# Values read back in longer runs, another order of the first fill, and half of the penalties ahead of the second half's turns

## What was changed

The values are stored to DRAM with the position outermost and the sample innermost (`v_d` is now [group, 16, 88, 128]), so that a partition of the load reads one run of 4 KB (8 samples of one position of one block). The load is two transfers of 88 partitions instead of eight of 11. For that the 88 rows of a group are ordered by block first and sample second, where they were ordered by sample first (`gspread`), and the 176 keys of a sample by position instead of odd and even positions apart (`kT`, `key_i`, the copy of the turned keys, which now reads every eighth number of PSUM in its innermost step).

`QUERIES` has tiles 2 and 3 behind tile 31 instead of ahead of tile 24. ACT's pieces of the first group stand behind the query of tile 0 instead of tile 3. POOL issues the fetch of the old blocks of group 2 right behind the first gather of written blocks, and no longer behind the first store.

On PE the two penalty products of half 0 of a pair stand in the odd slot before, ahead of the second half's turns; those of half 1 stay ahead of the scores. The wait for the exponentials goes with each.

```diff
@@ layout
-    v_d = nc.dram_tensor("values_by_group", [NG, ROWS * BLOCK, KVD], f32, kind="Internal").ap()
+    v_d = nc.dram_tensor("values_by_group", [NG, BLOCK, ROWS, KVD], f32, kind="Internal").ap()
-        turned = room[:, 0:2 * BLOCK * ROWS].rearrange("p (i f c o w) -> p i f c o w", i=2, f=GB, c=2, w=W)
+        turned = room[:, 0:2 * BLOCK * ROWS].rearrange("p (i f o w) -> p i f o w", i=2, f=GB, w=W)
-        vg = [half[0:HK, :].rearrange("p (f c d) -> p f c d", f=GB, c=2)
+        vg = [half[0:HK, :].rearrange("p (c f d) -> p c f d", f=GB, c=2)
-        gspread = sb("gspread", [128, 2, GB, W])
+        gspread = sb("gspread", [128, 2, W, GB])
@@ setup
-        QUERIES = list(range(8, 24)) + list(range(4)) + list(range(24, NT)) + list(range(4, 8))
+        QUERIES = list(range(8, 24)) + list(range(2)) + list(range(24, NT)) + list(range(2, 8))
-                        put(v.tensor_scalar(gspread[:, j, f, :], rd[:, j, :], in_group[:, f:f + 1], None, ALU.mult))
+                        put(v.tensor_scalar(gspread[:, j, :, f], rd[:, j, :], in_group[:, f:f + 1], None, ALU.mult))
@@ DVE, copy_keys
-                        c, o = int(kind[1]) % 2, 4 * (int(kind[1]) // 2)
-                        v.tensor_copy(kT[n % 2][:, :, c, o:o + 4, :].rearrange("p f o w -> p o f w"),
-                                      ps_m[bank][:, 0:4 * ROWS].rearrange("p (o f w) -> p o f w", o=4, w=W)).then_inc(s_empty[bank], 1)
+                        o = 4 * int(kind[1])
+                        v.tensor_copy(kT[n % 2][:, :, o:o + 4, :].rearrange("p f o w -> p o f w"),
+                                      ps_m[bank][:, 0:4 * ROWS].rearrange("p (o w f) -> p o f w", o=4, w=W)).then_inc(s_empty[bank], 1)
@@ POOL
-            make(pool.iota(key_i[:, :], pattern=[[1, 2], [2, HB], [BLOCK, W]], base=0, channel_multiplier=0))
+            make(pool.iota(key_i[:, :], pattern=[[1, BLOCK], [BLOCK, W]], base=0, channel_multiplier=0))
-                pool.dma_start(v_d[g, :, :].rearrange("(r o) c -> r o c", o=BLOCK), new[i][0:ROWS, :, 1, :]).then_inc(s_vst[i], 16)
+                pool.dma_start(v_d[g, :, :, :].rearrange("o r d -> r o d"), new[i][0:ROWS, :, 1, :]).then_inc(s_vst[i], 16)
                 fetch_new(i, rd_idx[0:ROWS, 1, i:i + 1])
+                if i == 0:
+                    fetch_old(0, rd_idx[0:ROWS, 0, 2:3])
             for i in range(2):
                 pool.wait_ge(s_gnew[i], 16)
                 past_waits()
                 store_values(i, i)
-                if i == 0:
-                    fetch_old(0, rd_idx[0:ROWS, 0, 2:3])
@@ SP, load_values
-                by_key = v_d[g, :, :].rearrange("(f w o c) d -> o w f (c d)", f=GB, w=W, c=2)
-                for o in range(HB):
-                    sp.dma_start(vg[i][W * o:W * o + W, :, :, :].rearrange("p f c d -> p f (c d)"), by_key[o]).then_inc(s_vin[i], 16)
+                by_key = v_d[g, :, :, :].rearrange("o (w f) d -> (o w) (f d)", f=GB)
+                for c in range(2):
+                    sp.dma_start(vg[i][:, c, :, :].rearrange("p f d -> p (f d)"), by_key[HK * c:HK * c + HK, :]).then_inc(s_vin[i], 16)
@@ ACT, queries
-                if n == 2:
+                if n == 24:
                     root(NT // 2 + 1)
                     a.activation(exp_of_zero[:, :], zcol[:, :], ACT.Exp)
-                if n == 3:
+                if n == 0:
                     first_pieces(0)
@@ PE
+            def penalties(it, k, half):
+                if k >= 2:
+                    pe.wait_ge(s_exp, 16 * it + k - 1 + half)
+                for i in range(2):
+                    mm(ps_u[half][:, i, 0:KEYS], mask_sel[:, k // 2 % 2, :],
+                       pens[:, bass.ds(4 * it + k // 4, 1), :].rearrange("p a k -> p (a k)"), start=True, stop=False)
+
-                    for g in range(G):
-                        if k >= 2 and g % 2 == 0:
-                            pe.wait_ge(s_exp, b - 1 + g // 2)
-                        mm(ps_u[g // 2][:, g % 2, 0:KEYS], mask_sel[:, k // 2 % 2, :], pens[:, bass.ds(4 * it + n, 1), :].rearrange("p a k -> p (a k)"), start=True, stop=False)
+                    if k == 0:
+                        penalties(it, k, 0)
+                    penalties(it, k, 1)
...
-                        pe.wait_ge(s_vin[kb // GB % 2], 16 * HB * (it + kb // 16) + 16 * HB)
+                        pe.wait_ge(s_vin[kb // GB % 2], 32 * (it + kb // 16) + 32)
...
+                if k % 2 == 1 and 0 < k < B - 1:
+                    penalties(it, k + 1, 0)
                 if 0 <= k // 2 - 1 < B // 2:
                     turn_half(it, k - k % 2, k % 2)
```

10 lines of the change are left out of this document (5 added, 5 removed).

## The computation

```python
q, k, v = x @ Wq.T, x @ Wk.T, x @ Wv.T            # 8 query heads, 4 key/value heads of 32; 32 tokens a sample
q, k = rope(rms(q)), rope(rms(k))
pos = kv_lens[:, None] + arange(32)
k_blocks[blk(pos), :, pos % 16, :] = k             # blocks of 16 positions; later writers win
v_blocks[blk(pos), :, pos % 16, :] = v
k_all, v_all = k_blocks[block_tables], v_blocks[block_tables]
allowed = (kpos <= pos) & (kpos > pos - 128)
p = softmax(where(allowed, q @ k_all.T * SCALE, -inf))
x = x + (p @ v_all) @ Wo.T
```

## Where the time went without the edit

| | |
|---|---|
| median of 3 timed runs | 487.46 us (485.27 to 488.79) |
| the profiled execution | 484.86 us, span 483.1 us, 1.76 us around it |
| busy share of the span | PE 83%, PEld 68%, DVE 70%, ACT 66%, POOL 38% |
| transfers | 89.76 MB in 68827 packets; 61931 of them under 2 KB, 23755 under 512 bytes |
| chain that ended last, by engine | PE 43%, ACT 16%, DMA 13%, DVE 13%, issue 8%, SP's queue 4% |

### One profiled run, no edit

How to read it: one execution, slowest core, us unless ns; L and a number is a source line. 1 busy time by engine, 2 the same in 40 slices (tenths; PEclk the granted TensorE clock), 3 DMA queues, 4 the chain that set the end, 5 groups by cost and what they waited for, 6 DMA issues and landing times.

```text
span 483.1 us, 15941 instructions
## 1 busy us (share of the span) xinstructions
PE 399.4 (83%) x5302; PEld 328.0 (68%) x5302; DVE 338.4 (70%) x1156; ACT 317.1 (66%) x1018; POOL 181.4 (38%) x196
## 2 busy tenths in 40 slices
PE   1656699888755489989999999999999999799995
PEld 0545589766533377767878777777777777577774
DVE  7974589954237188878878878888788888558441
ACT  4357577667934268677877786877777768357661
POOL 5300446572046136344353444542643435111000
PEclk9998999999976599999999999999999999979999
DMA  6999867585487977896876978958778689742200
GB/s 198 363 301 357 225 228 218 186 210 192 137 248 174 184 173 148 220 206 171 209 191 156 220 156 212 210 143 227 157 199 209 148 224 169 198 120 58 39 23 24
DMA packets 68827, 89.76 MB, mean 186 GB/s; under 512 B 23755, under 2 KB 61931, under 8 KB 66064
## 3 DMA queue, kind: packets, MB, share of 16 engines
q0 software_dynamic: 13952, 43.78, 34.4%
q1 hardware_dynamic: 46464, 37.51, 31.9%
q10 hardware_dynamic: 8376, 8.03, 4.9%
HBM read 78.94 MB, written 35.13 MB: 236 GB/s over the span
## 4 chain that ended last, share of the span: by engine, by line
PE 43%; ACT 16%; DMA 13%; DVE 13%; issue 8%; SPq 4%; ACTq 1%; POOLq 0%; DVEq 0%
PE bank L1489 8%; ACT p_room L1271 7%; PE score_banks L1509 5%; ACT pT_room L1280 5%; PE bank L1478 4%; PE bank L1459 4%; DVE nmax L796 3%; PE bank L1527 3%; DMA blocks_room<-q_spill 3%; DMA xin<-in_x_dram 3%; PE score_banks L1505 3%; SPq L1075 3%; PE bank L1473 2%; PE bank L1393 2%; DMA blocks_room<-values_by_group 2%
## 5 line engine op out<-in xcount | busy, mean ns | idle before, releaser
L1271 ACT ACTIVATE p_room<-score_banks,nmax 128x176 f32<-128x176 f32 x256 | 101.1, 401 | 76.9 <-DVE nmax L796 70.4
L927 POOL TENSOR_TENSOR rms<-rms,halfpow 128x8 f32<-128x8 f32 x30 | 54.8, 1828 | 120.2 <-DVE rms L602 120.2
L1489 PE MATMUL bank<-ident,p_room 128*88 128x128 f32 x512 | 82.0, 284 | 15.0 <-ACT pT_room L1280 15.0
L1280 ACT ACTIVATE pT_room<-bank 88x512 f32<-88x512 f32 x128 | 75.6, 590 | 16.1 <-PE bank L1489 15.0
L796 DVE TENSOR_REDUCE nmax<-score_banks 128x2 f32<-128x352 f32 x128 | 61.2, 520 | 31.6 <-PE score_banks L1509 31.4
L1489 PEld LDWEIGHTS bank<-ident,p_room 128*88 128x88 f32 x512 | 52.5, 125 | 31.0 <-issue 15.2
L1271 ACT ACTIVATION_READ_ACCUMULATOR p_room<-score_banks,nmax 128x1 f32 x256 | 50.9, 199 | 0.0
L788 DVE COPY blocks_room<-bank 128x352 f32<-128x352 f32 x64 | 32.9, 516 | 21.6 <-PE bank L1454 21.6
L1509 PE MATMUL score_banks<-blocks_room,qT 32*64 32x176 f32 x1024 | 37.1, 348 | 0.0
L1308 ACT ACTIVATE new<-old 88x512 f32<-88x512 f32 x56 | 35.2, 632 | 0.0
L1454 PE MATMUL bank<-ident,new 88*128 88x88 f32 x256 | 31.8, 250 | 3.2 <-DMA new<-written_blocks,rd_idx 1.7
(11 more groups left out here) (251 smaller groups left out, 936.3 us busy)
## 6 DMA issues: line engine op xcount, KB each, us to landing
values_by_group<-new POOLq DMA_DIRECT2D x16, 704.0 KB
blocks_room<-values_by_group SPq DMA_DIRECT2D x64, 88.0 KB
v_room<-values_by_group SPq DMA_DIRECT2D x64, 88.0 KB
xin<-in_x_dram SPq DMA_DIRECT2D x32, 128.0 KB, 2.5
x_spill<-v_room SPq DMA_DIRECT2D x32, 128.0 KB, 2.3
written_blocks<-new ACTq DMA_DIRECT2D x2, 2048.0 KB, 6.8
xin<-x_spill SPq DMA_DIRECT2D x32, 128.0 KB, 7.3
out_dram<-end_room SPq DMA_DIRECT2D x32, 128.0 KB, 4.3
```

Of the source, the lines that this page charges most:

```text
L927: pool.tensor_tensor(out=rms[:, i, 2, :], in0=rms[:, i, 1, :], in1=halfpow[:, :], op=ALU.pow).then_inc(s_rstd, 1)
L1271: last = a.activation(pex[:, k // 2 % 2, g, :], ps_u[half][:, i, 0:KEYS], ACT.Exp, bias=nmax[:, k // 2 % 2, g:g + 1], accum_out=rsum[:, k ...
L1280: a.activation(pT[:, 2 * half:2 * half + 2, :, :].rearrange("p g c r -> p (g c r)"), ps_t[0:HK, :], ACT.Copy).then_inc(s_ptc, 1)
L1489: last = turn_over(ps_t[0:HK, at:at + 128], pex[:, (k // 2 - 1) % 2, 2 * half + i, HK * c:HK * c + HK], ident[:, :])
```

## Expected

PE was taken as the bound, idle at the start, in the loop and at one late stall. 484.86 less 9.7, 6 and 2.6 gave 466.6, plus 2.6 for the median: 469 us, own range 463 to 475, wider 461 to 482.

## On the chip

Faster: a run takes 3.1% less time than it did.

The changed kernel takes 472.69 us, median of four runs (470.70 to 473.64), against 488.12 for the kernel before (485.27 to 488.99): a ratio of 0.969, 95% interval 0.964 to 0.974. The forecast was 469, range 461 to 482. The profiled execution took 470.7 us (span 469.0), 14.2 less than that of before.

What follows compares the result with a forecast made beforehand.

Steps and rivals of the forecast that it cites:

- Term 1: Start of attention: earlier gathers and two load issues let PE get the first values sooner, -9.7 us (-12.2 to -3.3).
- Late next is the gather of group 2: Start: this gather lands at 167.1, PE wants it at 163.5; 2.5 of the 3.6 us taken as lost.
- Term 2: Late in the run: query load issued sooner behind fewer value-load issues, so DVE's and PE's stall goes, -6 us (-7 to 0).
- With two issues of 0.3 us (the median) SP reaches it at about 398.4, 5.3 us earlier: Late stall: SP issues the query load 5.3 us sooner, where DVE waited 5.14 us.
- the longer runs give almost nothing: Value loads at the start: 4 KB runs hardly faster than 1 KB, from 81 against 77 engine-us per MB.
- Term 3: Loop: moved penalties save 0.15 us in some 17 cycles without ACT value pieces, -2.6 us (-9.5 to 0).
- Term 4: DVE's key copies: reading PSUM with a step of 32 bytes costs 0 us, up to +7.8.
- The cycles with value pieces shortened as much as the others: Loop: sign of being wrong, as only cycles without ACT value pieces were to gain 0.15 us.
- (a): Start or late stall: waits move rather than go; one of the two gives 475 us, both 481; chance 22%.
- (b): Loop: moved penalties shorten every pair, 9.5 us instead of 2.6, giving 462 us; chance 8%.
- (c): Loads: nothing comes of them since queues bind, not issues; only the loop's gain is left, 485 us; chance 8%.
- (d): Key copies: strided PSUM reads make the kernel slower, 492 us and more, from 1.5 us a copy; chance 5%.

Runs made afterwards that it cites:

- e3: Changed kernel with the fill order of the first groups undone (queries, ACT's first value pieces, POOL's group 2 gathers), new loads and moved penalties kept: 480.3 us.
- r_after: The changed kernel run once more, unaltered, on another chip as yardstick: 473.5 us, ratio 0.982 to the kernel before.
- e10: Changed kernel with group 4's gathers behind a store, x loads behind tile 4's query load, group 1's value load behind the first value product: 473.3 us.
- e5: Changed kernel with the same 4 KB runs, but each group of values loaded by eight issues of 22 rows instead of two of 88: 472.3 us.
- e1: Changed kernel with the penalties of both halves back between the wait for the exponentials and the scores: 474.9 us, ratio 0.984.

## Afterwards

### Why the prediction was right, and where its steps were not

**The time.** 472.7 measured, 469 forecast. The sum came out near because the first term was too large by 3 to 6 us in a sum of 18, while the sizes of the other two were close; that they were was luck, as shown below.

**Term 1, the start (-9.7): too large, at the step that names what is late next.** Up to the store the steps hold to 1.4 us: ACT's pieces at 115.7, the first gather at 118.95 (119.0), the second at 129.98 (131.4), the store at 131.38 (132.8). The store then took 11.1 us until SP could go on, not 8.9; in the twelve profiles with the new layout it took 10.7 to 11.6, in the two with the old one 8.9 and 9.6. I had bounded the cost of the spread store and put it at nothing; with the old fill order on both sides it is 1 to 2 us (10.7 in e3). PE had the load 12.7 us after its first issue, not 8. So PE went on at 155.17 and not at 151.4, still 8.5 us earlier than before. The step that failed is the one behind it: "Late next is the gather of group 2", of which I took 2.5 us as lost. That gather did come hardly earlier (it landed at 169.5 before and at 168.2 now), but PE, held by other waits, went to its keys only at 172.2. Late next were a gather that I had not looked at, of group 3's old values, and the query load of tile 4, which I had named as a sign of being wrong. From slot 6 to slot 10, 5.2 of the 8.8 us were lost again. The gather of group 2 was not far behind: in the kernel before PE went to its keys 12.5 us behind the first value product (163.65 to 176.12); by that distance it would have wanted them at 167.6, 0.6 us before they were there.

By the one pair of profiles the start is worth 3.6 us. By medians it is more: the whole gain is 15.4, the beat is worth 3.0 and the stall 6.9, which leaves 5.5; and putting back the fill order costs 6.7. The two need not contradict each other, since the old order's start was 5 us apart in two profiles (180.10 and 185.09). So I would now give 5 to 7, from the fill order alone, as an estimate: on the chip of r_after the ratio of 0.982 makes the whole gain some 9 us, less than beat and stall together, and the kernel before is the less certain side.

What sets the end of the start is settled in part. From the issue of the first gather to tile 0 it takes 55.4 to 60.1 us in all fourteen profiles, and seven arrangements of the transfers or of PE's work gave no gain that the medians tell. When one late transfer was brought forward, another wait stood in its place: the query load, the gather of group 3, the value load, the gather of group 2. By that the fill order's gain is that of an earlier first gather, 5.7 us, and hardly more. Why these transfers need that long is open: with 2.2 MB of others held back (e10) the gather of group 2 took 15.5 us from its issue where it took 17.2, and landed 0.8 us earlier. The Trainium skill (DMA: Bandwidth & Descriptors, Why a DMA increments its semaphore by 16 and not by 1) says that a transfer is spread over the largest number of engines, up to 16, that divides the outermost dimension of both its sides; by that one of 88 rows would use 11 engines and one of 128 rows all 16. SP's packet counts fit that: for 96 more issues of the same runs e5 has 1056 packets more, 11 for each. What more engines would give no run shows, and other group sizes were not tried.

**Term 2, the late stall (-6): size right, by luck; the step "With two issues of 0.3 us (the median) SP reaches it at about 398.4, 5.3 us earlier" failed.** The stall is gone, worth 6.9. I had it that SP's issues held the query load, and that "the longer runs give almost nothing". The two issues took 2.43 us, not 0.6, and the query load left 3.15 us sooner, too little for a wait of 5.14 had it still taken its 15.4 us. With eight issues as slow as before and long runs the stall is gone as well. I had compared two queues in one stretch, 81 and 77 engine-us per MB, whose packets differ in more than length. Over the whole run the same bytes in longer runs cost SP's queue 282 engine-us less (225 to 310 over all profiles). The Trainium skill (Perfetto Trace Analysis, DMA Optimizations) says that transfers below 2 KB have a significant overhead each and that batching them to 4 KB or 8 KB can pay much; here the same shows for the runs inside one transfer, with 20 to 27 engine-us per MB between 1 KB and 4 KB. How 1.1 us of all engines per load become 5 us of a query load was not taken further.

**Term 3, the loop (-2.6): the size came out, the place did not, so the size is luck.** The moved penalties are worth 2.99 us between first and last tile (e1 against the changed kernel). The idle rows moved as the step said: half of the two penalties' 0.30 us went out of A's wait, and where ACT makes value pieces 0.15 us became a longer wait for the norms. But the step wanted 0.15 us from each of 17 cycles without value pieces, and inside the body of the loop these gain nothing either. From tile 9 to 10 ACT copies the norms without value pieces ahead of them, from 10 to 11 with pieces, and from 11 to 12 without, but there the body of the loop, four tiles long, begins again (start of the product with `w3T`, us):

| tile | 9 | 10 | 11 | 12 |
|---|---|---|---|---|
| changed | 263.17 | 272.56 | 282.32 | 291.79 |
| e1 | 264.11 | 273.51 | 283.27 | 293.09 |

The steps are 9.39 and 9.40, 9.76 and 9.76, 9.47 and 9.82. Of the 2.99 us, 1.89 come from the five steps of the last kind and 0.99 from the six steps from tile 23 to 29, where no value pieces stand ahead of the norms any more. The wait that the step put at nothing is that for the norms in the cycles without pieces. Timelines of PE and ACT in such a cycle, the kernel before and then the changed one:

```profile
275.76 0.27 PE L1538 MATMUL bank<-ident,rrep 128*128 128x128 f32 x1
276.24 0.38 ACT L1290 ACTIVATE norm<-bank 128x256 f32<-128x256 f32 x1 [0.44 <-PE bank L1538]
276.77 0.65 PE L1527 MATMUL bank<-pT_room,v_room 88*32 88x64 f32 x32
```

```profile
270.50 0.27 PE L1546 MATMUL bank<-ident,rrep 128*128 128x128 f32 x1
270.98 0.38 ACT L1290 ACTIVATE norm<-bank 128x256 f32<-128x256 f32 x1 [0.44 <-PE bank L1546]
271.50 0.65 PE L1533 MATMUL bank<-pT_room,v_room 88*32 88x64 f32 x32
```

In both B's value products start 0.15 us behind the copy of the norms, as they do where PE is listed as waiting for it (267.37 behind 266.84 + 0.38 in the kernel before), and the copy comes 0.48 us behind PE's turn of the reciprocal sums. So the 0.15 us by which B's scores start earlier were lost again here too. Where the steps do gain the copy comes only 0.31 us behind the turn (290.20 behind 289.89); why it does was not looked at. "The cycles with value pieces shortened as much as the others" was one of my signs of being wrong, and it came: within the body neither kind did.

**Term 4, the key copies (0): right.** 515 ns against 516. The Trainium skill (Advanced Engine Details and Errata, Memory Cachelines) gives lines of 8 bytes in PSUM and says that access which is not in a row slows matmuls there. DVE's copies of 32-bit numbers with a step of 32 bytes show no such cost.

**The rivals.** (a), that the waits move rather than go, happened in part at the start. (b) is refuted by the 2.99 us. (c), that only the penalties pay, is refuted by e1, which keeps most of the gain without them. (d) is refuted by the 515 ns.

**Where each part's worth lies:** fill order 5 to 7 us (an estimate), the new load 6.9 (a late stall that this kernel happens to have, and for which the run length is enough), penalties 3.0, strided copies nothing that can be measured, nor the number of issues once the runs are long.

### What to carry to other kernels

When a wait at the start of a pipeline is to be shortened, list every transfer that is issued in the next 20 us with its consumer, not only the one that is late now: here four landed within 13 us of each other (155 to 168), and several of them took their turn as the next bound. Change run length and number of issues apart before believing either: here eight issues could be put back without the stall, and the run length, which had looked free, was enough to remove it. And check a gain in a loop cycle by cycle: a right total can come from other cycles than the ones that were reasoned about.

### What the runs showed of the hardware that I had not expected

- The same 11.5 MB loaded in runs of 4 KB instead of 1 KB cost SP's queue 24 engine-us per MB less, whether in two issues or in eight (2184 and 2186 engine-us against 2466; 20 to 27 over all fourteen profiles).
- A store whose 512-byte pieces go 44 KB apart took 10.7 to 11.6 us in twelve profiles; side by side it took 8.9 and 9.6 in two.
- 3 us of unused products ahead of a wait raised the granted clock behind it from 0.50 to 0.72, without moving the end by anything measurable.
- PE stopped for 1.4 to 2.3 us inside a group of 32 like products, at the same product in three kernels, while the DMA engines were busy 87 to 91%.
- DVE copies of 352 numbers out of PSUM with a step of 32 bytes took 515 ns, in a row 516.
